# Sign sums made ahead of the down stage, features on partitions in the output product, and the gate's product on GpSimd

## The chip, the cores and the metric

The kernel runs on the 8 cores of one Trainium2 chip, each with its own half of one batch entry. The metric is the device time of the slowest core in microseconds. The engines are TensorE (PE), VectorE (DVE), ScalarE (ACT), GpSimd (POOL) and SyncE (SP), which only issues DMAs; ScalarE and GpSimd issue DMAs too.

## What is computed

From the reference, cut to what matters (s = 4096 tokens, 2048 features, batch 4; float32 in and out):

```python
xn = _layernorm(x, axis=-1)
# linear attention, 16 query heads, 4 key/value heads of 128
sq, sk = elu(q) + 1, elu(k) + 1            # q, k, v = xn @ W.T + b
attn = (sq @ (sk.T @ v)) / (sq @ sk.sum + 1e-6)
s = attn @ Wo.T
# feed-forward with the signs of its weights, 8192 hidden
hidden = relu((xn @ sign(up_w).T) * up_scale)
out = (hidden @ sign(down_w).T) * down_scale * output_scale
x = x + s * silu(out)
```

## The kernel before

Each core has 2048 tokens of its own (T) and computes keys and values for all 4096. The big products run as Strassen-like schemes: 7 block products in place of 8, with sums of the weight blocks and of the activation blocks made by VectorE and GpSimd. The order of the work is written out by hand: every engine has its own program, with semaphores between them, and an engine runs its program strictly in order. SP's program is a list of DMAs with waits; a wait there holds all that stands behind it.

Stage by stage:

1. **Keys and values** (TensorE L454 and L464, 32 subtiles of 128 tokens, until about 323 us). VectorE makes the statistics and, in L758, k + bias; L760 takes the min with 0, ScalarE's L1173 the exponential, L768 the max and the sum. Beside it run the first jobs. A **job** k (32 in all, NJ) reads one block of the down weights, takes its sign (`sign_job`, ScalarE L1151), makes four sums of fp8 signs (`job_sum`, GpSimd L1412) and stores seven blocks into wS (`job_store`, SP L1556). Jobs 0 to 5 (NKV) run here. GpSimd also writes and reads back a small tensor for the bound of the scales (usS), and `scale_bound` uses it at subtile 10.
2. **Pairs** (`pair(g)`, TensorE L540, NPAIR = 40). g = 0 to 7 are the query projection with attention, g = 8 to 39 the up projection. A pair is the seven products p1, p6, p2, p7, p5, p4, p3 of 16 matmuls each. p2 writes into p1's bank and needs ScalarE's `copy_s1` (L1189) first; p4 needs VectorE's `u3` (L823); p3 needs `c22` (L827), ahead of which VectorE makes the weight sums of the next pair (`w_sums`, L780 to L789). ScalarE's order in an up pair: copy_s1, sign of half of the next weights, relu 0, sign of the other half, both halves of `sign_job(job_of(g-1))`, relu 1 to 3. GpSimd's order: `load_w(g+2)`, `job_sum(job_of(g-2), 3)`, `load_job(job_of(g))`, `job_sum(job_of(g-1), 0..2)`. Jobs 6 to 31 are loaded at g = 9 to 34 (`job_of`, J0 = 9). For k >= NKV there is one buffer of signs, so `sign_job(k)` waits until the store of k - 1 has landed (j_out):

```python
if k >= NKV:
    e.wait_ge(j_out[(k - 1) % 2], 16 * ((k - 1) // 2 + 1))
```

3. **The output projection Wo** (TensorE L586, 14 half products, 1329 to 1528 us). It needs Wo loads (`load_wo`, GpSimd L1454). Its result, in tiles of 128 tokens x 512 features, goes to sS in HBM.
4. **The down product** (TensorE L637, from 1528 us). Seven outer products (OUTER: p1, p2, p6, p7, p5, p4, p3) with seven inner ones each (INNER: p1, p2, p6, p7, p5, p4, p3), 49 products of 64 matmuls. The hidden activations are the stationary operand (f16), the signs the moving one (fp8). An inner p2 needs ScalarE's `copy_s` (L1321) of p1. The outer products p2, p5, p4 and p3 each give 16 tiles of output. Their weights come through a ring of five buffers, from wS, or from w2S where a second level of sums is needed.

**The second level of sums** is `l_sums(j)` (GpSimd L1469), 56 of them (NL), four operations each: `l_load` reads a piece of wS, `l_store` writes w2S. Before, j is ordered by outer product (j // 8), so it can start only when all jobs are stored: `l_load` and `l_store` stand in SP's program for j = 0 to 5 (last pairs and Wo) and j >= 20 (down stage, in front of ring loads), and in ScalarE's program for j = 6 to 19, ahead of its down work. GpSimd runs sums 0 to 2 ahead of the Wo loads.

**An output tile** (down stage): VectorE adds the bank to an accumulator into t_g (`down_final`, L1103; for outer p5 L1085 and L1088), multiplies by the down scale (`scale`, L1058), ScalarE takes silu (L1331), VectorE multiplies by the stored attention output (`finish`, L1064), GpSimd adds x (`residual`, L1498) and issues two loads for a later tile (L1491, L1492), ScalarE stores the tile (`y_store`, L1295). t_g has four buffers; the next use waits for the store of the last. For outer p5 GpSimd also makes 12 additions (`add_to_acc`, L1506). ScalarE's order: silu of four tiles, stores of these four, and so on; the copy of the next p1 stands behind the silus of the fourth block.

## Time and profile before

| what | value |
|---|---|
| median of 3 runs | 2395.87 us (2395.53 to 2524.72) |
| the profiled execution's own time | 2385.7 us |
| its span, slowest core (core 5) | 2384.1 us |
| spans of the eight cores | 2355.6 to 2384.1 us |
| mean granted TensorE clock, by core | 0.959 to 0.964 |

All durations below come from the profiled execution on core 5; its span is the time from the first to the last instruction, and its own time is 1.6 us more. The median of the runs is 10 us above it.

### The profile page before, as it was taken

The numbers are of one execution on the slowest core, as the hardware profiler recorded it, in microseconds if no ns is written. First come the engines' busy times: TensorE is split into PE (matmuls) and PEld (weight loads), VectorE is DVE, ScalarE is ACT, GpSimd is POOL, SyncE is SP. The second block draws the span as 40 slices with busy tenths as digits, with TensorE's granted clock in tenths as the row PEclk, the third lists the DMA queues.
The fourth block names the chain that finished last, engine by engine and source line by source line (L and its number), as shares of the span: only waits on it lengthen the run. The fifth ranks groups of instructions, "written<-read, shape, count | busy, mean of one in ns | idle before, by whom it ended". The sixth has DMA issues, their size and how long they took to land.

```text
span 2384.1 us, 30913 instructions; the slowest of 8 cores (2355.6 to 2384.1 us)
## 1 busy us (share of the span) xinstructions
PE 2166.4 (91%) x10432; PEld 991.2 (42%) x10432; DVE 1443.8 (61%) x1641; ACT 720.4 (30%) x707; POOL 1042.5 (44%) x748
## 2 busy tenths in 40 slices
PE   4889999999999999999999899849596898896987
PEld 2445544444444444444444344324242343343433
DVE  3779967776444445454445269623677867558577
ACT  2454335664555555555543200000101000001011
POOL 1341000000344343434334248797778889236244
PEclk8999999999999999999999999979898999998989
DMA  9974323436887888888975978958799687787984
GB/s 189 184 209 163 111 48 98 107 98 155 181 204 183 216 193 216 187 210 193 213 179 167 197 210 287 289 143 252 199 260 291 192 252 202 235 241 211 251 250 139
DMA packets 266601, 465.07 MB, mean 195 GB/s; under 512 B 14528, under 2 KB 194752, under 8 KB 253392
## 3 DMA queue, kind: packets, MB, share of 16 engines
q1 hardware_dynamic: 205568, 307.00, 41.5%
q0 software_dynamic: 33728, 117.53, 27.4%
q10 hardware_dynamic: 27152, 38.58, 5.1%
q8 instruction: 86, 1.41, 0.2%
q14 instruction: 67, 0.55, 0.1%
HBM read 393.85 MB, written 157.29 MB: 231 GB/s over the span
## 4 chain that ended last, share of the span: by engine, by line
PE 61%; DMA 16%; POOL 9%; issue 7%; DVE 3%; SPq 2%; ACT 1%; POOLq 0%; DVEq 0%; ACTq 0%
PE psB L540 17%; PE psA L540 11%; PE psC L540 11%; DMA r<-wS 8%; POOL r L1469 7%; PE psA L637 4%; PE psC L637 3%; PE psB L637 3%; PE ps_v L464 3%; PE ps_k L454 3%; DMA y<-r 2%; DMA r<-wv_cm 2%; PE psM L637 1%; PE psN L637 1%; DMA usS<-r 1%
## 5 line engine op out<-in xcount | busy, mean ns | idle before, releaser
L1469 POOL TENSOR_TENSOR r<-r 128x1024 fp8e4<-128x1024 fp8e4 x224 | 507.4, 2291 | 187.4 <-DMA r<-wS 179.3
L540 PE MATMUL psB<-r 128*128 128x512 f16 x1920 | 437.9, 379 | 0.0
L637 PE MATMUL psA<-r 128*128 128x512 fp8e4 x800 | 196.0, 402 | 108.9 <-ACT r L1321 61.0
L540 PE MATMUL psC<-r 128*128 128x512 f16 x1280 | 291.9, 379 | 0.0
L540 PE MATMUL psA<-r 128*128 128x512 f16 x1280 | 291.9, 379 | 0.0
L1412 POOL TENSOR_TENSOR r<-r 128x1024 fp8e4<-128x1024 fp8e4 x128 | 260.6, 2036 | 63.4 <-ACT r L1151 52.8
L540 PEld LDWEIGHTS psB<-r 128*128 128x128 bf16 x1920 | 187.8, 98 | 225.6
L999 DVE TENSOR_TENSOR r<-r 128x2048 f16<-128x2048 f16 x112 | 225.8, 2082 | 8.1 <-PE psB L637 3.1
L1403 POOL DMA_DIRECT2D r<-dn_pre x64 | 35.4, 556 | 401.6 <-ACT r L1151 314.5
L637 PE MATMUL psC<-r 128*128 128x512 fp8e4 x768 | 180.5, 390 | 32.4 <-ACT r L1321 17.6
L540 PEld LDWEIGHTS psC<-r 128*128 128x128 bf16 x1280 | 125.2, 98 | 150.6
L540 PEld LDWEIGHTS psA<-r 128*128 128x128 bf16 x1280 | 125.0, 98 | 149.6
L637 PE MATMUL psB<-r 128*128 128x512 fp8e4 x800 | 180.7, 379 | 0.0
L637 PEld LDWEIGHTS psA<-r 128*128 128x128 f16 x800 | 81.1, 102 | 217.5 <-issue 134.4
L1236 ACT ACTIVATE r<-r,uscb 128x1024 f16<-128x1024 f32 x96 | 110.3, 1148 | 194.8 <-DVE r L827 184.7
L819 DVE TENSOR_TENSOR r<-psB,r 128x1024 f32<-128x1024 f32 x40 | 49.0, 1225 | 198.1 <-PE psB L540 198.1
L1331 ACT ACTIVATE r<-r,os_bc 128x512 f32<-128x512 f32 x64 | 46.1, 722 | 394.4 <-DVE r L1058 394.4
L1498 POOL TENSOR_TENSOR r<-r 128x512 f32<-128x512 f32 x64 | 84.4, 1319 | 159.9 <-DVE r L1064 159.3
L464 PE MATMUL ps_v<-r 128*128 128x512 bf16 x512 | 120.8, 390 | 16.2 <-DVE r L771 12.7
L1390 POOL DMA_DIRECT2D r<-wq_pre x16 | 8.5, 534 | 289.6 <-PE psC L540 181.1
L1151 ACT ACTIVATE r<-r 128x2048 fp8e4<-128x2048 bf16 x64 | 119.2, 1901 | 46.4 <-DMA wS<-r 39.5
L454 PE MATMUL ps_k<-r 128*128 128x512 bf16 x512 | 120.0, 388 | 14.2 <-DVE r L758 6.8
(183 smaller groups left out, 2815.6 us busy)
## 6 DMA issues: line engine op xcount, KB each, us to landing
r<-hS SPq DMA_DIRECT2D x28, 2048.0 KB, 14.2
r<-wS SPq DMA_DIRECT2D x82, 512.0 KB, 10.8
r<-dn_pre POOLq DMA_DIRECT2D x64, 512.0 KB, 7.7
r<-up_pre POOLq DMA_DIRECT2D x64, 512.0 KB, 7.4
hS<-r SPq DMA_DIRECT2D x32, 1024.0 KB, 7.6
r<-w2S SPq DMA_DIRECT2D x56, 512.0 KB, 8.1
wS<-r SPq DMA_DIRECT2D x26, 896.0 KB, 9.0
w2S<-r SPq DMA_DIRECT2D x42, 512.0 KB, 6.2
```

Source lines behind the costliest of these rows:

```text
L454: mm = e.matmul(ps_k[:, :], xd[:, dc, :], wkb[:, dc * KD:(dc + 1) * KD], start=(dc == 0), stop=(dc == DC - 1))
L464: mm = e.matmul(ps_v[:, :], xd[:, dc, :], wvb[:, dc * KD:(dc + 1) * KD], start=(dc == 0), stop=(dc == DC - 1))
L540: mm = e.matmul(CHAIN[p][:, j * 512:(j + 1) * 512], w[:, c * 128:(c + 1) * 128], x[:, c * 1024 + j * 512:c * 1024 + (j + 1) * 512], start= ...
L637: mm = e.matmul(BK[4 * bank_set(o, p) + b], h[:, col:col + 128], w[:, c * 512:(c + 1) * 512], start=(p in ("p1", "p6", "p5") and hf == 0 a ...
L819: e.tensor_tensor(c_u2, PB[:, :], c_s1, ALU.add).then_inc(u2_s, 1)
L999: e.tensor_tensor(h_slot(o, out)[:, cols], h_slot(o, one)[:, cols], h_slot(o, two)[:, cols], op).then_inc(hs_s, 1)
L1151: e.activation(job_sign(k, 2 * half, 2), job_raw(k, half), AF.Sign, saturate=False).then_inc(jsg_s, 1)
L1236: op = e.activation(hst_of(g, ["a11", "a22", "a12", "a21"][k]), CQ[k], AF.Relu, scale=usc[:, f:f + 1])
L1331: e.activation(t_g[b], t_g[b], AF.Silu, scale=os_bc[:]).then_inc(silu_s, 1)
L1412: e.tensor_tensor(jf(k, out), jf(k, one), jf(k, two), ALU.subtract, saturate=False).then_inc(jt_s, 1)
L1469: e.tensor_tensor(out, one, two, ALU.subtract, saturate=False).then_inc(lt_s, 1)
L1498: e.tensor_tensor(t, t, x_ld[k], ALU.add).then_inc(yadd_s, 1)
```

## The change

The sign sums of the second level are made earlier: l_sums(j) is now ordered by groups of four jobs (j = 7 * group + outer product), so a group can start when its four jobs are stored. 38 of the 56 stand in the pair stage (one per pair for g = 9 to 28, two for g = 29 to 37), three in the Wo stage by SP, 11 by ScalarE ahead of its down work, four behind its second copy. Jobs 6 to 13 move into the query pairs with two sign buffers; jobs 14 to 31 are loaded at g = 9 to 26 and still have one buffer. Sums get a fourth buffer. SP's program of the down stage has no sum DMAs any more.

The Wo and the down product change their operands: weights stationary, activations moving, so features lie on partitions and y and x go through HBM with features first (the host transposes). The down scale then is one value per partition and goes into the silu's scale; `scale` is gone. `finish` is gone from VectorE; GpSimd multiplies and adds. t_g has six buffers. The min of k goes: ScalarE takes exp(k + b - 1) with one added to the bias, and VectorE min and max. `scale_bound` moves from subtile 10 to 15, GpSimd's wait for usS from job 1 to job 3.

```diff
-J0 = 9
+NJQ = 8
+J0 = NQ + 1
...
+LJ = {g: [g - 9] for g in range(9, 29)}
+LJ.update({g: [2 * g - 38, 2 * g - 37] for g in range(29, 38)})
+LUP = 38
+LX = 41
+LACT = 52
+LBUF = [3 if 20 <= j < LUP and j % 2 else 2 for j in range(LX)] + [
+    (j - LX) % 2 for j in range(LX, NL)]
...
         def job_of(g):
-            return g - J0 + NKV if J0 <= g < J0 + NJ - NKV else None
+            if 0 <= g < NJQ:
+                return NKV + g
+            k = g - J0 + NKV + NJQ
+            return k if g >= J0 and k < NJ else None
...
             def sign_job(k, half):
                 if half == 0:
                     e.wait_ge(j_in[k % 2], 32 * (k // 2 + 1))
-                    if k >= NKV:
+                    if k >= NKV + NJQ:
                         e.wait_ge(j_out[(k - 1) % 2], 16 * ((k - 1) // 2 + 1))
-                    elif k >= 2:
+                    if 2 <= k <= NKV + NJQ:
                         e.wait_ge(j_out[k % 2], 16 * (k // 2))
...
             # ScalarE, pairs
+                    if g < NQ:
+                        sign_job(job_of(g - 1), 0)
...
-                if job_of(g - 1) is not None:
+                if g >= NQ and job_of(g - 1) is not None:
                     sign_job(job_of(g - 1), 0)
                     sign_job(job_of(g - 1), 1)
...
             # GpSimd, pairs, behind job_sum(job_of(g - 1), 0..2)
+                for j in LJ.get(g, []):
+                    l_sums(j)
...
             # GpSimd, behind the pairs
-            for j in range(3):
-                l_sums(j)
-            for blk in (0, 1, 3):
-                load_wo(blk)
-            l_sums(3)
-            load_wo(2)
+            for blk in (0, 1, 3, 2):
+                load_wo(blk)
+            for j in range(LUP, NL):
+                l_sums(j)
...
             def residual(n):
-                k, t = n % 4, t_g[n % 4]
+                k, t = n % 4, t_g[n % 6]
+                e.wait_ge(silu_s, n + 1)
+                e.wait_ge(s_in[k], 16 * (n // 4 + 1))
+                e.tensor_tensor(t, t, s_ld[k], ALU.mult).then_inc(gs_s, 1)
+                e.wait_ge(xr_in[k], 16 * (n // 4 + 1))
                 e.wait_ge(gs_s, n + 1)
                 e.tensor_tensor(t, t, x_ld[k], ALU.add).then_inc(yadd_s, 1)
...
             # SP, pairs: l_store of the pair before and l_load of this one
             # between blocks_store(g - 1) and sums_store(g - 1)
+                    for j in LJ.get(g - 1, []):
+                        l_store(j)
+                    for j in LJ.get(g, []):
+                        l_load(j)
...
             # TensorE, down product
-                    col = (hf * 8 + c) * 512 + b * 128
-                    mm = e.matmul(BK[4 * bank_set(o, p) + b], h[:, col:col + 128],
-                                  w[:, c * 512:(c + 1) * 512],
+                    col = (hf * 8 + c) * 512
+                    mm = e.matmul(BK[4 * bank_set(o, p) + b],
+                                  w[:, c * 512 + b * 128:c * 512 + (b + 1) * 128],
+                                  h[:, col:col + 512],
...
             # TensorE, Wo product
-                            hr[k % 4][:, c * 512 + tt * 128:c * 512 + (tt + 1) * 128],
-                            w[:, c * 1024 + piece * 512:c * 1024 + (piece + 1) * 512],
+                            BK[b], w[:, c * 1024 + b * 128:c * 1024 + (b + 1) * 128],
+                            hr[k % 4][:, c * 512:(c + 1) * 512],
...
             # ScalarE, gate
-                e.activation(t_g[b], t_g[b], AF.Silu, scale=os_bc[:]).then_inc(silu_s, 1)
+                e.activation(t_g[n % 6], t_g[n % 6], AF.Silu,
+                             scale=dsc[:, feat:feat + 1]).then_inc(silu_s, 1)
```

## Rows read from the trace of the kernel before

**Rows 1.** The page's busy times: us, share of the span, instructions

```profile
PE 2166.4 (91%) x10432; PEld 991.2 (42%) x10432; DVE 1443.8 (61%) x1641; ACT 720.4 (30%) x707; POOL 1042.5 (44%) x748
```

**Rows 2.** Windows by stage: busy us of each engine, granted clock, DMA share, GB/s

```profile
600.00:1320.00 720.00, 720.00 (x3338) 326.42 (x3336) 339.88 (x385) 365.10 (x259) 295.01 (x228) 1.00 0.82 194
...
1528.00:2372.00 844.00, 702.17 (x3140) 311.12 (x3138) 549.83 (x476) 63.17 (x95) 556.51 (x381) 0.91 0.78 226
```

**Rows 3.** Timeline of TensorE: start us, us, what, idle before it

```profile
130.69 5.53 PE L464 MATMUL ps_v<-r 128*128 128x512 bf16 x16 [10.87 <-DVE r L771]
...
882.39 3.62 PE L540 MATMUL psC<-r 128*128 128x512 f16 x16
...
1329.13 5.36 PE L586 MATMUL psA<-r 128*128 128x512 bf16 x16 [8.00 <-DMA r<-wo_pre]
...
1581.06 5.68 PE L637 MATMUL psA<-r 128*128 128x512 fp8e4 x16 [38.53 <-ACT r L1321]
...
2364.94 7.07 PE L637 MATMUL psB<-r 128*128 128x512 fp8e4 x32
```

**Rows 4.** Waits of TensorE from 1528 to 2385: total us, times, longest

```profile
PE psA L637 <- ACT r L1321: 61.0, 3, 38.5
...
PE psC L637 <- ACT r L1321: 17.6, 1, 17.6
```

**Rows 5.** Timeline of ScalarE and its queue around the first down p2

```profile
1549.24 0.37 ACTq L1288 DMA_DIRECT2D w2S<-r  x1
...
1580.33 1.07 ACT L1321 COPY r<-psA 128x512 f32<-128x512 f32 x2 [220.99 <-issue]
```

**Rows 6.** Timeline of GpSimd in one up pair

```profile
880.35 1.11 POOL L1403 DMA_DIRECT2D r<-dn_pre  x2 [13.66 <-ACT r L1151]
...
888.85 2.02 POOL L1412 TENSOR_TENSOR r<-r 128x1024 fp8e4<-128x1024 fp8e4 x1
```

**Rows 7.** Timeline of ScalarE, signs of jobs, first and last of six

```profile
756.34 3.71 ACT L1151 ACTIVATE r<-r 128x2048 fp8e4<-128x2048 bf16 x2 [1.89 <-DMA wS<-r]
...
876.09 3.71 ACT L1151 ACTIVATE r<-r 128x2048 fp8e4<-128x2048 bf16 x2 [0.78 <-DMA wS<-r]
```

**Rows 8.** DMA issues, pairs and down stage: size, median us to landing

```profile
wS<-r SPq DMA_DIRECT2D x25, 896.0 KB, 9.1
...
y<-r ACTq DMA_DIRECT2D x48, 256.0 KB, 5.6
```

**Rows 9.** Timeline of GpSimd at the end of the pairs

```profile
1301.52 8.80 POOL L1469 TENSOR_TENSOR r<-r 128x1024 fp8e4<-128x1024 fp8e4 x4 [22.98 <-DMA r<-wS]
1310.26 4.28 POOL L1454 DMA_DIRECT2D r<-wo_pre  x8
```

**Rows 10.** Timeline of VectorE, last weight sum and c22 of a pair

```profile
879.27 0.69 DVE L789 TENSOR_TENSOR r<-r 128x1024 bf16<-128x1024 bf16 x1
879.88 1.22 DVE L827 TENSOR_TENSOR r<-psC,r 128x1024 f32<-128x1024 f32 x1
```

**Rows 11.** Timeline of VectorE beside GpSimd's sums

```profile
1305.96 2.49 DVE L801 TENSOR_TENSOR r<-r 128x1024 f16<-128x1024 f16 x1
```

**Rows 12.** Timeline of VectorE, down stage, twelve sums with and without GpSimd

```profile
1932.54 31.57 DVE L999 TENSOR_TENSOR r<-r 128x2048 f16<-128x2048 f16 x12
...
2177.10 16.90 DVE L999 TENSOR_TENSOR r<-r 128x2048 f16<-128x2048 f16 x12
```

**Rows 13.** Timeline of ScalarE in a query pair

```profile
479.06 0.69 ACT L1214 ACTIVATE r<-psN,ceps 128x512 f32<-128x512 f32 x1 [2.33 <-PE psN L512]
...
486.83 0.69 ACT L1214 ACTIVATE r<-psN,ceps 128x512 f32<-128x512 f32 x1 [3.38 <-PE psN L512]
```

**Rows 14.** Timeline of GpSimd, output tiles

```profile
1704.88 1.28 POOL L1498 TENSOR_TENSOR r<-r 128x512 f32<-128x512 f32 x1
...
1707.81 1.28 POOL L1498 TENSOR_TENSOR r<-r 128x512 f32<-128x512 f32 x1
```

**Rows 15.** Timeline of GpSimd, 32 operations of sums beside VectorE's

```profile
1942.42 80.43 POOL L1469 TENSOR_TENSOR r<-r 128x1024 fp8e4<-128x1024 fp8e4 x32 [2.27 <-DMA r<-wS]
```

More of the change, by code:

```diff
@@ L262, in build @@
         kb_s = sem("kb_s")
[L263 removed]
+        bk1_s = sem("bk1_s")
         ke_s = sem("ke_s")
@@ L328, in build @@
         pl_s = sem("pl_s")
-        ds_in = [sem(f"ds_in{i}") for i in range(2)]
         s_in = [sem(f"s_in{i}") for i in range(4)]
@@ L336, in build @@
         yadd_s = sem("yadd_s")
-        y_out = [sem(f"y_out{i}") for i in range(4)]
+        y_out = [sem(f"y_out{i}") for i in range(6)]
         def xn_dst(st):
@@ L409, in l_buf, with l_last, l_before, l_place @@
         def l_buf(j):
-            return 2 if j < LX else (j - LX) % 2
+            return LBUF[j]
         def l_nth(j):
-            return j + 1 if j < LX else (j - LX) // 2 + 1
+            return LBUF[:j + 1].count(LBUF[j])
+        def l_last(buf):
+            return LBUF.count(buf)
+        def l_before(j):
+            return max([q for q in range(j) if LBUF[q] == LBUF[j]], default=None)
+        def l_place(j):
+            return j // 7, j % 7
         def tensor_program(e):
@@ L767, in vector_program @@
                     e.wait_ge(kv_s, st - 1)
-                e.scalar_tensor_tensor(sk_t[p], kb[p], 0.0, ke[p],
-                                       ALU.max, ALU.add).then_inc(sk_s, 1)
+                e.scalar_tensor_tensor(sk_t[p], ke[p], 1.0, kb[p],
+                                       ALU.min, ALU.max).then_inc(sk_s, 1)
                 e.wait_ge(vps_s, st + 1)
@@ L1075, in down_final @@
                     n = EMIT[1][p] * 16 + k * 4 + b if p in EMIT[1] else None
-                    if n is not None and n >= 4:
-                        e.wait_ge(y_out[n % 4], 16 * (n // 4))
+                    if n is not None and n >= 6:
+                        e.wait_ge(y_out[n % 6], 16 * (n // 6))
                     e.wait_ge(mm3_s, 4 * product(o, inner) + b + 1)
@@ L1080, in down_final @@
                         e.wait_ge(*acc_ready(o, 0, b))
-                        e.tensor_tensor(t_g[b], bank, acc3, ALU.add).then_inc(t1_s, 1)
+                        e.tensor_tensor(t_g[n % 6], bank, acc3, ALU.add).then_inc(t1_s, 1)
                         e.tensor_tensor(acc1, bank, acc1, ALU.add).then_inc(fin_s, 1)
@@ L1102, in down_final @@
                         else:
-                            e.tensor_tensor(t_g[b], bank, other, ALU.add).then_inc(t1_s, 1)
-                    if n is not None:
-                        scale(n)
-                        if b >= 1:
-                            finish(n - 1)
-                if p in EMIT[1]:
-                    finish(EMIT[1][p] * 16 + k * 4 + 3)
+                            e.tensor_tensor(t_g[n % 6], bank, other, ALU.add).then_inc(t1_s, 1)
             for o in range(NOUT):
@@ L1350, in scalar_program @@
                     copy_v11()
+                    for j in range(LACT, NL):
+                        l_store(j)
+                        if j + 2 < NL:
+                            l_load(j + 2)
                 if OUTER[o] in EMIT[1]:
@@ L1413, in job_sum, with l_sums @@
                                 saturate=False).then_inc(jt_s, 1)
+            def l_sums(j):
+                raw = l_raw[l_buf(j)].bitcast(FP8).rearrange("p (k c n) -> p k c n", k=2, c=2)
+                y11, y12 = raw[:, 0, :, 0:512], raw[:, 0, :, 512:1024]
+                y21, y22 = raw[:, 1, :, 0:512], raw[:, 1, :, 512:1024]
+                t = l_sum[l_buf(j)].bitcast(FP8).rearrange("p (t c n) -> p t c n", t=4, c=2)
+                t1, t2, t3, t4 = [t[:, i, :, :] for i in range(4)]
+                e.wait_ge(l_in[l_buf(j)], 16 * l_nth(j))
+                if l_nth(j) >= 2:
+                    e.wait_ge(l_out[l_buf(j)], 16 * (l_nth(j) - 1))
+                if l_buf(j) == 3 and l_nth(j) == 1:
+                    e.wait_ge(j_out[1], 16 * (NJ // 2))
+                for i, (out, one, two) in enumerate([(t1, y12, y11), (t3, y22, y12),
+                                                     (t2, y22, t1), (t4, y21, t2)]):
+                    if i >= 2:
+                        e.wait_ge(lt_s, 4 * j + [None, None, 1, 3][i])
+                    e.tensor_tensor(out, one, two, ALU.subtract, saturate=False).then_inc(lt_s, 1)
             for k in range(NKV):
```

230 lines of the change are left out of this document (100 added, 130 removed).

## Prediction

> **What bounds the kernel now.** I read the busy shares first: TensorE works 91% of the span, nothing else passes 61% [rows 1]. So a change gains only where TensorE waits, and loses wherever it makes TensorE wait. The windows by stage say where that is: the up projection (pairs g = 8 to 39) has no gap at all, 720 of 720 us, while the down stage is busy for 702 of 844 us [rows 2]. A down product is 64 matmuls; 16 of them take 3.45 us, so the 49 products need 49 x 13.81 = 677 us. The stage has 844 - 702 = 142 us of gaps, and 25 us go to matmuls at the lower of the two clock levels behind the gaps (granted clock 0.91 on average; the first 16 after a gap take 5.68 where others take 3.62 [rows 3]: 2.1 us each time). TensorE's waits there name ScalarE's copy of p1 above all (61.0 and 17.6 us) [rows 4], and ScalarE is late because its queue holds stores that wait for GpSimd's sign sums: the store of sum 16 leaves at 1549.2, three more follow, and only at 1580.3 comes the copy that p2 needs [rows 5]. The question is whether the sums, moved into the pair stage, stay hidden there.
>
> **The pair stage: 38 of the 56 sums move here.** A pair takes 24.17 us. I added up a loop that the change lengthens. For a job k (sign of a down weight block) ScalarE signs; GpSimd then issues the next load, makes three sums, issues a weight load in the next iteration, makes the fourth; SP stores; and the sign of job k+1 waits for that store to land, since one buffer serves all jobs from k = 14. From rows: sign 3.71 (876.09 to 879.80), GpSimd 880.35 to 890.87 [rows 6, 7], store landing 9.1 [rows 8]: together 23.9. The starts of six signs, 756.34 to 876.09, are 119.75/5 = 23.95 us apart, those that waited for the store [rows 7]. The loop is thus as long as the pair, which is why TensorE doesn't feel it.
> The change puts l_sums(j), four GpSimd operations, between the third and the fourth sum of the job: they stand last in iteration g, the fourth sum in iteration g+1. Four alone are 4 x 2.02 = 8.1 [rows 6]; four took 8.80 us [rows 9] with three VectorE sums of two SBUF operands between them, 0.24 more for each, and four such in a loop give 1.0. Loop: 23.95 + 8.1 + 1.0 = 33.0 us. From below it is 30.5 (no conflict, and a store that lands in 7.5 because less is moved per microsecond), from above 35.5 (rival 2). ScalarE is in order: after the sign come three relus (3 x 1.15) and the copy that frees p1's bank, so a late sign delays TensorE once a slack is used up. That slack: p2 can start when p6 ends, 892.8 in this pair (p3's start at 882.39 and three products on [rows 3]); less the copy (1.0), the relus and the sign (3.71) the sign may start at 884.5 and starts at 876.09: 8.4 us. Signs with this wait run from g = 10 to 27, 17 intervals: 17 x (33.0 - 24.17) - 8.4 = **+142 us**.
> From g = 29 to 37 no jobs are left but there are two sums per pair, 16 to 18 us of GpSimd in 24.17. The weight sums of VectorE (four of 0.69) stand ahead of c22, which ends at 879.88 + 1.22 = 881.1 [rows 10]; p3 starts at 882.4 [rows 3], a slack of 1.3 us. Beside GpSimd's sums the same kind of operation took 2.49 instead of 0.69 [rows 11]. If three of the four meet one, c22 comes 3 x 1.8 = 5.4 later, 4.1 past the slack, and now and then the fourth too: 4.5 for nine pairs = **+40 us** (0 if they miss each other; 9 x (4 x 1.8 - 1.3) = 53 if all meet).
> Twelve VectorE sums of 128x2048 took 31.57 us while GpSimd worked and 16.90 while it had none [rows 12]. The Trainium skill, SBUF — State Buffer, Who interferes with whom, has a rule for it: a VectorE instruction with two SBUF inputs and a GpSimd one that reads SBUF hold a shared port each for its whole instruction and block the other. It speaks against this change, and the trace agrees in kind, not in size: by the rule the twelve could wait 2.01 each, 12 x (1.41 + 2.01) = 41 us, where the row has 31.57. Taken whole it would make c22 4 x 2.01 late, 6.7 past the slack, 61 us for nine pairs, and the sum 21 us longer.
>
> **The query stage.** Eight jobs (k = 6 to 13) move to g = 0 to 7. ScalarE's two signs of 1.9 us go into gaps of 2.33 and 3.38 us [rows 13], so they are nearly hidden; their GpSimd sums fall beside VectorE's work. No row shows it; by the 1.8 us above, one or two conflicts per pair that reach TensorE would be 2.5 us, 20 in eight pairs. Bounds 0 and 20, I take **+6**, nearer to the gaps that fit.
>
> **The start.** VectorE's min of k is dropped (off TensorE's path), and the wait for the scale bound's transfer moves later on GpSimd. One gap of 10.87 us stands there [rows 3]; its last cause is a job store that landed late on full queues, which the change helps only indirectly: 0 to -13 us, I take **-8**.
>
> **Entry of the Wo product.** GpSimd issues its weights at 1310.3, behind a sign sum begun at 1301.5 [rows 9]; TensorE then waits 8.00 us and runs 1.7 slower [rows 3]. Now nothing stands ahead: **-13** with two small VectorE stalls of the stage (bounds -15 and -8).
>
> **The down stage.** 18 sums are left for the Wo stage. The new sum 51, ScalarE's last before the copy, has the place in the chain of the old 16, whose store left at 1549.2 [rows 5], 7 us after p1's end (1581.06 - 38.53 [rows 3]); the wait for the fourth Wo block is gone ahead of it, and I take 4 us of gap and ramp instead of 38.5. Ring loads and w2S loads no longer sit behind waits for sums. Per output tile GpSimd now does a multiply and an add (nearest row: 1.28) and two issues: row 1704.88 to 1707.81 is 2.92 for one add [rows 14], so a tile is 2.92 + 1.28 and half a microsecond from the one to the other = 4.7, four are 18.9 against 13.8 of a product; but 16 tiles are 75 of an outer step's 97 us, and six buffers carry the lag. One place fails: in the outer product p5 GpSimd also makes 12 additions; counted from inner p5's end its block 1 ends at 22 (four additions to 3, then 18.9) and block 2 at 46 (additions 6, then 18.9); ScalarE stands in block 2's stores so long, then come four silus (3), and the copy of the next p1 is due at 41.4: 8.4 + 2.1 of ramp remain of the 17.6 [rows 4]. With 5 for strays, 20 of 167 stay: **-147** (bounds -100 and -157). The matmul's operands change places (fp8 stationary, f16 moving). The up stage has f16 moving at the same 3.45 per 16: cost 0; bounds -5 and +5.
> VectorE loses two operations per tile (scale and product); they gain nothing by themselves, beyond what stands above.
>
> **The tail.** Now 2384.1 - 2372.0 = 12.1 us [rows 3]. In the last outer product GpSimd starts block 1 3.4 us before inner p5's end and ends block 2 after 2 x 18.9, 6.8 us past TensorE's end (27.6); the last four tiles, without loads, are 3.1 each, 12.4, a silu 0.8, and a store lands in 5.6 [rows 8]: a tail of 25.6, **+13.5** (bounds 0 and 20).
>
> **Sum**, on the profiled execution's own 2385.7: -8 + 6 + 142 + 40 - 13 - 147 + 13.5 = +33.5, 2419.2. The median of the runs is 2395.87, 0.43% above the profiled execution; by the same ratio 2429 us. What is won in the down stage is spent in the pair stage.
>
> **The rivals.**
> 1. The pair stage hides the sums: were the job store's landing not in the loop, GpSimd's idle (295 busy of 720 us) would be enough. Then 142 goes and 40 becomes 20: 2257, or 2267 us, faster. For it: GpSimd idles 14 us per pair. Against it: just that idle is the wait for the sign which the loop makes. It holds if the loop stays below about 24.7. Chance 0.15.
> 2. The shared port decides, slower: seven GpSimd sums in each loop stretched to 2.51 (80.43 us for 32 beside VectorE's sums [rows 15]) make it 35.5: 17 x 11.35 - 8.4 = 185; 53 in the late pairs; 20 in the query stage. 2385.7 - 8 + 20 + 185 + 53 - 13 - 147 + 13.5 = 2489, or 2500 us. It decides from about 1.5 us more loop than I took. Against it: VectorE's sums often fall where GpSimd waits. Chance 0.28.
> 3. GpSimd, at 4.7 us per tile or more, bounds the output steps: the gaps that the output path makes today stay (the copy's three beside the first: 61.0 - 38.5 + 17.6 = 40.1 [rows 4], with 2.1 of ramp each, less the 10.5 already taken), +36: 2455, or 2466 us. It decides above 6 us a tile. Chance 0.10.
> The forecast has the rest, 0.47.
>
> **How the numbers follow.** The low end is the forecast with loop 30.5 (99), late pairs 10 and no query cost: 2336, 2346 scaled, and a little more: 2335. The high end is rival 2 and a little more, 2510. Rival 1 lies outside. Faster by over 2% (below 2348): rival 1 and the edge, 0.18; slower by over 2% (above 2444): rivals 2 and 3 without their lower parts, with the forecast's upper part, 0.40; within 2%, which is about what a measurement of this kernel can tell from no change, 0.42.
>
> **What would show it.** Right: signs of the jobs some 33 us apart for g = 10 to 27, each with a wait for the store; TensorE gaps of 5 to 9 us before p2 in the up pairs, named ScalarE's copy; no gap of 38 us at the first down p2; a down stage near 697 us; a tail near 25 us. Wrong: a gapless pair stage (rival 1), pairs above 35 us (rival 2), gaps before p2 in outer products 5 and 6 (rival 3).

## The result, and the profile after

The changed kernel takes 2546.89 us (median of four runs, 2545.37 to 2548.78) where the kernel before takes 2397.7: ratio 1.0626, 95% interval 1.0605 to 1.0647. One of the four runs of the kernel before fell into a slower state (2524.72 us) and is left out of the ratio. The changed kernel is slower by 6%, where 2429 us and "within 2%" was forecast, outside the range of 2335 to 2510.

I cut each core's span at its first matmul of every stage (the timeline of TensorE, core by core) and took the median of the eight cores, in us:

| stage | before | after | difference | forecast |
|---|---|---|---|---|
| keys and values, up to the first pair | 318.8 | 330.1 | +11.3 | -8 |
| pairs, up to the first Wo matmul | 1003.6 | 1262.4 | +258.8 | +178 (6 + 142 + 40, less some 10 of the Wo entry) |
| Wo product | 198.2 | 204.5 | +6.3 | -3 (the rest of the 13) |
| down stage | 837.4 | 719.0 | -118.4 | -147 |
| tail | 12.1 | 16.2 | +4.1 | +13.5 |

The pairs by period (from one of ScalarE's copies of p1 to the next, median of the cores): g = 0 to 10 take 339.3 us for 296.5, +42.8; g = 10 to 27 take 603.9 for 435.1, +168.8; g = 28 to 38 take 320.9 for 265.9, +55.0 (11, 18 and 11 periods); the gap ahead of Wo gives 7.8 back.

The page's busy times (as [rows 1]), of its slowest core:

```profile
PE 2250.2 (88%) x10432; PEld 1007.1 (40%) x10432; DVE 1475.3 (58%) x1483; ACT 713.6 (28%) x707; POOL 1126.8 (44%) x796
```

TensorE's waits over the whole span: what, total us, times, longest.

```profile
PE psC L566 <- DVE r L854: 97.6, 25, 5.2
PE psA L566 <- ACT r L1202: 41.2, 16, 4.4
PE psB L566 <- DVE r L850: 24.7, 21, 6.7
...
PE psM L547 <- DVE r L891: 16.1, 6, 4.7
PE psC L661 <- ACT r L1341: 12.8, 1, 12.8
```

L566 is the matmul of the pairs, L854 VectorE's c22, L850 its u3, L1202 ScalarE's copy of p1. Before, TensorE waited 61.0 us for the copy in the down stage [rows 4] and for nothing in the up pairs [rows 2]. Now the waits stand in the pairs, mostly for VectorE, and not in the late pairs alone: from us 700 to 1290, where the loop stands, they are 69.2 us for c22, 40.6 for the copy and 17.2 for u3.

**The loop of the up pairs.** ScalarE's signs of jobs (L1161), timeline, as [rows 7]:

```profile
907.98 3.71 ACT L1161 ACTIVATE r<-r 128x2048 fp8e4<-128x2048 bf16 x2 [19.72 <-DMA wS<-r]
942.99 3.71 ACT L1161 ACTIVATE r<-r 128x2048 fp8e4<-128x2048 bf16 x2 [20.40 <-DMA wS<-r]
```

and GpSimd between them, as [rows 6]:

```profile
912.23 1.11 POOL L1429 DMA_DIRECT2D r<-dn_pre  x2 [13.88 <-ACT r L1161]
913.35 6.59 POOL L1438 TENSOR_TENSOR r<-r 128x1024 fp8e4<-128x1024 fp8e4 x3
919.90 9.70 POOL L1456 TENSOR_TENSOR r<-r 128x1024 fp8e4<-128x1024 fp8e4 x4
929.54 1.10 POOL L1416 DMA_DIRECT2D r<-up_pre  x2
930.65 2.02 POOL L1438 TENSOR_TENSOR r<-r 128x1024 fp8e4<-128x1024 fp8e4 x1
```

The circle can be added up: sign 3.71, 0.54 to GpSimd, load 1.11, three sums 6.59, the moved four (L1456) 9.70, weight load 1.10, fourth sum 2.02, and 10.3 from its end at 932.67 to the next sign, which waited for the store: 35.0, the distance of the signs. Sixteen signs from 729.91 to 1254.08 are 34.94 apart.

**The query pairs.** GpSimd, VectorE and TensorE, timelines:

```profile
447.13 1.11 POOL L1429 DMA_DIRECT2D r<-dn_pre  x2 [20.60 <-ACT r L1161]
448.25 7.13 POOL L1438 TENSOR_TENSOR r<-r 128x1024 fp8e4<-128x1024 fp8e4 x3
455.32 1.10 POOL L1416 DMA_DIRECT2D r<-wq_pre  x2
```

```profile
434.10 0.69 DVE L807 TENSOR_TENSOR r<-r 128x1024 bf16<-128x1024 bf16 x1 [4.23 <-DMA r<-wq_pre]
```

```profile
437.93 0.38 PE L547 MATMUL psM<-r,kvb 128*128 128x512 bf16 x1 [3.25 <-DVE r L891]
```

The load of the next weights (L1416) stands behind a job load and three sums that wait 20.6 us for ScalarE's sign; it leaves 0.7 us behind the copy of p1 (454.66), where the kernel before issued it 3.5 us ahead of that copy. VectorE's weight sums (L807) wait for it, and TensorE for VectorE.

**The late pairs.** VectorE, timeline, as [rows 10]:

```profile
1444.13 1.21 DVE L850 TENSOR_TENSOR r<-psB,r 128x1024 f32<-128x1024 f32 x1
1445.27 1.36 DVE L807 TENSOR_TENSOR r<-r 128x1024 bf16<-128x1024 bf16 x1
1446.73 2.31 DVE L810 TENSOR_TENSOR r<-r 128x1024 bf16<-128x1024 bf16 x1
1449.14 2.31 DVE L813 TENSOR_TENSOR r<-r 128x1024 bf16<-128x1024 bf16 x1
1451.55 0.69 DVE L816 TENSOR_TENSOR r<-r 128x1024 bf16<-128x1024 bf16 x1
1452.16 1.22 DVE L854 TENSOR_TENSOR r<-psC,r 128x1024 f32<-128x1024 f32 x1
```

Beside GpSimd's sums a VectorE sum of two SBUF operands takes 2.31 and not 0.69 us, and c22 (the last row) comes late. A sum with one operand in PSUM takes 1.21 as ever. GpSimd at that time, eight sums in a row:

```profile
1432.41 18.49 POOL L1456 TENSOR_TENSOR r<-r 128x1024 fp8e4<-128x1024 fp8e4 x8 [10.76 <-DMA r<-wS]
```

**Wo, down stage and tail.** TensorE, timeline, as [rows 3]:

```profile
1605.49 3.61 PE L611 MATMUL psA<-r 128*128 128x512 bf16 x16 [3.00 <-ACT r L1249]
1657.66 5.62 PE L611 MATMUL psA<-r 128*128 128x512 bf16 x16 [10.56 <-DMA r<-aS]
...
1833.97 6.20 PE L661 MATMUL psA<-r 128*128 128x512 f16 x16 [8.39 <-ACT r L1341]
...
2341.30 5.14 PE L661 MATMUL psC<-r 128*128 128x512 f16 x16 [12.76 <-ACT r L1341]
```

The entry of Wo waits 3.0 us where it waited 8.0, but 52 us later TensorE waits 10.6 for a block of the stored activations. The gap of 38.5 at the first down p2 is 8.4 now.

### The profile page after: what moved, and what is told of

It reads as the page before. It is cut to its first block, busy times and chain, and to the rows that moved or that the text cites. A ratio compares the mean times of both kernels' runs of the same rounds, so it can differ in the third digit from the quotient of the medians.

```text
span 2546.8 us, 30719 instructions; the slowest of 8 cores (2513.3 to 2546.8 us)
## 1 busy us (share of the span) xinstructions
PE 2250.2 (88%) x10432; PEld 1007.1 (40%) x10432; DVE 1475.3 (58%) x1483; ACT 713.6 (28%) x707; POOL 1126.8 (44%) x796
## 4 chain that ended last, share of the span: by engine, by line
PE 40%; DMA 21%; POOL 19%; issue 11%; DVE 4%; ACT 3%; SPq 1%; POOLq 0%; ACTq 0%; DVEq 0%
POOL r L1456 10%; DMA r<-wS 9%; PE psA L661 6%; DMA hS<-r 5%; POOL r L1438 5%; PE psB L661 5%; PE psC L661 5%; PE ps_k L480 5%; PE ps_v L490 5%; PE psC L566 3%; PE psB L566 3%; PE psM L661 2%; PE psN L661 2%; DMA r<-wq_pre 2%; PE psA L566 2%
## 5 line engine op out<-in xcount | busy, mean ns | idle before, releaser
L1456 POOL TENSOR_TENSOR r<-r 128x1024 fp8e4<-128x1024 fp8e4 x224 | 510.7, 2301 | 235.7 <-DMA r<-wS 227.7
L566 PE MATMUL psB<-r 128*128 128x512 f16 x1920 | 448.1, 385 | 29.9 <-DVE r L850 24.7
L566 PE MATMUL psC<-r 128*128 128x512 f16 x1280 | 334.0, 418 | 97.6 <-DVE r L854 97.6
L566 PE MATMUL psA<-r 128*128 128x512 f16 x1280 | 302.8, 389 | 41.2 <-ACT r L1202 41.2
L1438 POOL TENSOR_TENSOR r<-r 128x1024 fp8e4<-128x1024 fp8e4 x128 | 269.6, 2106 | 113.6 <-ACT r L1161 103.1
L566 PEld LDWEIGHTS psB<-r 128*128 128x128 bf16 x1920 | 188.2, 99 | 267.8 <-issue 54.1
L566 PEld LDWEIGHTS psC<-r 128*128 128x128 bf16 x1280 | 133.6, 106 | 285.2 <-issue 165.8
L1161 ACT ACTIVATE r<-r 128x2048 fp8e4<-128x2048 bf16 x64 | 119.8, 1900 | 327.5 <-DMA wS<-r 326.4
L566 PEld LDWEIGHTS psA<-r 128*128 128x128 bf16 x1280 | 126.6, 100 | 202.9 <-issue 63.3
L661 PE MATMUL psA<-r 128*128 128x512 f16 x800 | 185.6, 386 | 21.8 <-DMA r<-wS 9.1
L661 PE MATMUL psC<-r 128*128 128x512 f16 x768 | 175.1, 381 | 12.8 <-ACT r L1341 12.8
L661 PE MATMUL psB<-r 128*128 128x512 f16 x800 | 180.7, 379 | 0.0
L1028 DVE TENSOR_TENSOR r<-r 128x2048 f16<-128x2048 f16 x112 | 170.3, 1588 | 12.1 <-PE psM L661 8.1
L854 DVE TENSOR_TENSOR r<-psC,r 128x1024 f32<-128x1024 f32 x64 | 78.1, 1220 | 128.8 <-PE psC L566 128.8
L480 PE MATMUL ps_k<-r 128*128 128x512 bf16 x512 | 131.2, 415 | 13.5 <-DMA r<-wk_cm 7.6
L1352 ACT ACTIVATE r<-r,dsc 128x512 f32<-128x512 f32 x64 | 44.9, 719 | 333.8 <-DVE r L1119 167.1
L490 PE MATMUL ps_v<-r 128*128 128x512 bf16 x512 | 130.1, 412 | 5.6 <-DMA r<-wv_cm 5.6
L661 PEld LDWEIGHTS psA<-r 128*128 128x128 fp8e4 x800 | 79.1, 99 | 121.1 <-issue 30.7
```

The lines of the kernel that those rows point to most:

```text
L480: mm = e.matmul(ps_k[:, :], xd[:, dc, :], wkb[:, dc * KD:(dc + 1) * KD], start=(dc == 0), stop=(dc == DC - 1))
L490: mm = e.matmul(ps_v[:, :], xd[:, dc, :], wvb[:, dc * KD:(dc + 1) * KD], start=(dc == 0), stop=(dc == DC - 1))
L566: mm = e.matmul(CHAIN[p][:, j * 512:(j + 1) * 512], w[:, c * 128:(c + 1) * 128], x[:, c * 1024 + j * 512:c * 1024 + (j + 1) * 512], start= ...
L661: mm = e.matmul(BK[4 * bank_set(o, p) + b], w[:, c * 512 + b * 128:c * 512 + (b + 1) * 128], h[:, col:col + 512], start=(p in ("p1", "p6", ...
L854: return e.tensor_tensor(c, bank[:, :], c, ALU.add)
L1028: e.tensor_tensor(h_slot(o, out)[:, cols], h_slot(o, one)[:, cols], h_slot(o, two)[:, cols], op).then_inc(hs_s, 1)
```

## The experiments

Stage times below are medians of the eight cores, as in the table. All edits are to the changed kernel unless another is named. The start (keys and values) took 314.1 to 337.5 us in the fourteen programs run here, most of which have the same code there, so whole times are compared with some care and stages by themselves.

**1. The fourth sum first.**

```diff
-                if job_of(g - 2) is not None:
+                if 2 <= g <= NQ and job_of(g - 2) is not None:
                     job_sum(job_of(g - 2), 3)
...
-                    for i in range(3):
+                    for i in range(4 if g >= NQ else 3):
                         job_sum(job_of(g - 1), i)
```

> The fourth sum of each job from g = 9 on stands right behind the other three, ahead of l_sums, so the job's store leaves before the four moved sums. Theory (the loop sign, sums, l_sums, store, landing sets the 34.9 us of the up pairs g = 10 to 27): the loop loses the 9.7 us of l_sums and the weight load, 3.8 + 1.1 + 8.6 + 10.4 = 24 us; what is left over 24.2 is contention of seven GpSimd sums with VectorE, which I put at 1 to 4 us: pairs 25 to 28, whole 2547 - 17 x (34.9 - 26.7) = about 2408 (2385 to 2430). Rival (the port between VectorE and GpSimd sets the period, whatever the order): the pairs stay above 33 and the whole above 2515.

2434.53 us (before on the same chip 2392.67). Pairs 1262.4 to 1133.9; g = 10 to 27 take 486.1 for 603.9, 27.0 each. All of GpSimd's sums are still there; what stood between sign and store is shorter. The new order also moved the sums against VectorE's, though: VectorE's eight sums of a pair lost 8.9 us to GpSimd in the changed kernel and lose 3.3 here (what they take over 0.69 each, g = 10 to 27, median of the cores). So this run alone does not part the loop from the shared port. Two readings do: in the changed kernel every sign from the second on waits for a store and the circle above adds up to the distance of the signs, and the late pairs, with eight sums beside VectorE and no loop, take some 30 us and not 35. The loop set the time of these pairs; how much of the gain of 6.5 us per pair is fewer meetings was not separated. The slowest core is 45 us above the median one (16 in the changed kernel), so the whole ends 5 us above the expected range.

**2. Query sums behind the weight load.**

```diff
                 if job_of(g - 2) is not None:
-                    job_sum(job_of(g - 2), 3)
+                    for i in range(0 if g <= NQ + 1 else 3, 4):
+                        job_sum(job_of(g - 2), i)
...
-                if job_of(g - 1) is not None:
+                if g > NQ and job_of(g - 1) is not None:
```

> Only in the query stage: the sums of a job stand behind the next weight load instead of ahead of it, so no load of w waits for ScalarE's sign. Theory (the weight load that left 4 us late and landed 10.7 later is what stretches the query pairs from 27.3 to 31 to 35): the nine periods sum falls from 291 to about 260, the whole by 25 to 35 us, to about 2517. Rival (the sums themselves slow VectorE through the shared port): under 8 us of change, 2540 to 2550.

g = 0 to 10: 312.7 us for 339.3, 26.6 less; the profiled run's slowest core 2513.7. The late weight load was 27 of the 43 us. Periods of 29.5 stay where the kernel before has 27.8.

**3. The wait for the scale bound.** GpSimd's wait for usm_out back at k = 1.

> GpSimd's wait for the transfer of the scale bound stands at k = 1 again, ahead of the first job's sums, as in the kernel before. Theory (without it the first job store leaves 14 us earlier into full queues, the sign of the fourth job waits for it 20 us and not 14, and TensorE's gap grows from 10.9 to 16.3 with a second one of 9.7): the stage of keys and values falls by about 11 us in the median of the cores, 330 to 319, the whole to about 2536. Rival (the new order of VectorE and ScalarE in this stage, the min that is gone and the exp that waits for sk_s, costs it): the stage stays within 3 us of 330.

337.5 us for the start, 2563.65 for the whole: no gain. What the theory read was real in that execution, on core 5 of the changed kernel:

```profile
131.99 6.01 PE L490 MATMUL ps_v<-r 128*128 128x512 bf16 x16 [16.26 <-DVE r L798]
176.75 5.82 PE L490 MATMUL ps_v<-r 128*128 128x512 bf16 x16 [9.70 <-DVE r L798]
```

On core 5 of this run the first gap is 4.1 us and the second is gone, and the stage is no shorter. The stage's granted clock differs: its median over the cores is 0.875 here, 0.927 in the changed kernel and 0.946 in the kernel before. The two cores of the changed kernel that ran the start below 0.89 had the smallest gaps too (19 and 24 us in all, 33 to 48 on the others), so the smaller gap can't be laid to the edit. Cores of like clock (0.927 to 0.938) took 322.6 and 331.1 us here and 325.2 to 333.7 in the changed kernel: the theory has no support. The scatter goes with that clock: nine kernels with the changed kernel's start had medians of 0.937 to 0.952 and took 314.1 to 324.3 us, one at 0.931 took 323.0, and the three at 0.909 to 0.927 took 327.6 to 330.1. The +11.3 of the start can't be laid to an edit.

**4. Short sums in the late pairs.** l_sums for 20 <= j < 38 on 16 columns of each row, the rest of the blocks not computed.

> The four operations of each moved sum j = 20 to 37 (pairs g = 29 to 37) work on 16 columns per row instead of 512; the rest of each block is left as it was. Order, waits, loads and stores stay. Theory (GpSimd's eight sums per pair meet VectorE's w_sums and h_sums and make c22 and u3 late): the late pairs fall from 29.5 to 24.2 to 25, the whole by 40 to 50 us, to about 2502. Rival (the loads and stores of w2S blocks, or their waits in SP's queue, delay the h stores and weight loads): the late pairs stay above 28, the whole above 2535.

2494.95 us; g = 28 to 38 take 271.6 for 320.9, each of the last nine 24.2. The transfers and waits, all still there, cost nothing here; GpSimd's time does.

**5 and 6. Short sums in both kernels.** The same edit, from the second use of each buffer on, in the kernel before and in the changed one. Most of the w2S blocks' content is left out.

> The kernel before, with the sums of the w2S blocks on 16 columns instead of 512 from the second use of each buffer on (53 of 56; the rest of each block is left as it was). Theory (the down stage's gaps come from the sums in GpSimd's and ScalarE's queues, not from the output path): its 837 us fall to 700 to 730, the median core's 2372 to about 2250. Rival (the output tiles' own path, VectorE's two products and four buffers, holds TensorE): the stage stays above 760. The number also says what of the 118 us that the changed kernel gained there the move alone could give.

> The changed kernel with all of these sums on 16 columns from the second use of a buffer on; every order, wait, load and store stays. Theory (what costs in the pair stage is GpSimd's time in the loop and its meeting with VectorE, not the added transfers): the loop is 3.8 + 1.1 + 8.6 + 10.4 and some issue, 24.2 to 25.5 us in pairs 10 to 27, the late pairs 24.2, the query pairs stay at 31 to 35; the pair stage falls from 1262 to 1050 to 1065, the down stage by up to 12. Rival (the extra transfers and their places in SP's queue stretch the loop): pairs 10 to 27 stay above 28.

Before: the down stage falls from 837.4 to 757.5, less than expected and at the edge of the rival. After: pairs 1096.7, down stage 711.2. So of the down stage's 126 us between 837.4 and 711.2, the time of the sums is 80 and everything else in the change is 46. Not all of the 46 is the output path: the shortened kernel before keeps the sums' loads and stores in this stage, and TensorE still waits 16.9 us there for w2S blocks (mean of the cores), of which nothing is left in the changed kernel. The 18 sums still there cost 719.0 - 711.2 = 8. In g = 10 to 27 the periods are 27.1, between the two expectations: two signs of this run,

```profile
917.20 3.71 ACT L1161 ACTIVATE r<-r 128x2048 fp8e4<-128x2048 bf16 x2 [13.35 <-DMA wS<-r]
...
944.65 3.71 ACT L1161 ACTIVATE r<-r 128x2048 fp8e4<-128x2048 bf16 x2 [10.21 <-DMA wS<-r]
```

are 27.45 apart, and the circle of above gives that, with 2.33 us for four short operations:

```profile
929.11 2.33 POOL L1458 TENSOR_TENSOR r<-r 128x32 fp8e4<-128x32 fp8e4 x4
```

**7. Both orders.** The edits of 1 and 2 together.

> The changed kernel with both orders at once: the job's fourth sum ahead of l_sums, and in the query stage the sums behind the weight load. If the two costs are separate they add: pairs 1134 - 22 = 1112, the median core 2388 - 22 = 2366, the slowest about 2385, within 1% of the kernel before (ratio 0.985 to 1.005). If the query pairs' time only moves into the next wait: nothing beyond the first order, ratio above 1.005.

Ratio to the kernel before 1.0084 (1.0048 to 1.012); pairs 1116.9. The two gains add nearly in full, but with the late pairs' cost left the kernel is still not faster.

**8 and 9. Another moment for the late sums.** In 8, on top of 7, a wait of GpSimd ahead of l_sums; in 9, SP's stores and loads of these blocks moved too, and the copy of p1 set ahead of the last silus behind outer p5.

```diff
+                if 29 <= g < 38:
+                    e.wait_ge(ws_s, 4 * (g + 2))
                 for j in LJ.get(g, []):
                     l_sums(j)
```

> As the last, and in pairs g = 29 to 37 GpSimd waits for VectorE's w_sums of the next pair before it starts its eight sums, so that they fall into the 14 us in which VectorE has only sums with one SBUF input. Theory (only the meeting of two-input sums of VectorE with GpSimd's sums costs, 1.62 us each, and only ahead of c22 and u3): the late pairs fall from 30 to 24.5 to 26, the whole by 35 to 45 us against the last, the slowest core near 2345, ratio to the kernel before 0.97 to 0.985. Rival (any time of GpSimd beside VectorE costs, or the later weight load does): the late pairs stay above 28 and the ratio within 0.01 of the last one's.

> In the run before this one GpSimd never waited for w_sums: its sums began when the wS block landed, 8 us after a load that SP held behind the blocks store, at the moment the first h_sums began. Now, for g from 29, SP stores and loads these blocks behind the a11 store, some 10 us earlier, and the wait for the next pair's w_sums stays. Also, after outer product p5, ScalarE copies the next p1 before its last four silus. Theory (the phase decides: sums begun right behind w_sums meet only two h_sums, 3.2 us against a slack of 2.8): late pairs 24.2 to 26, the pair stage 35 to 45 us below 1122. Rival (eight sums of GpSimd cost 5.6 us in a pair wherever they stand): late pairs stay above 28. For the copy: TensorE's gap behind outer p5 falls from 12.8 to 3 to 6 us, the down stage by 7 to 10 below 718; rival (VectorE's additions or the stores of block 2 are as late as the silus): gap above 9. Whole, if both hold: slowest core about 2345, ratio 0.975 to 0.987.

Ratios 1.0005 (0.9971 to 1.0039) and 1.006 (1.0035 to 1.0085); the late pairs stay near 30 in both. Neither tested the theory: GpSimd waited 10 to 12 us a pair for a block to land, not for w_sums. The copy of 9 shows a stall that only changes its name. TensorE:

```profile
2180.25 3.61 PE L661 MATMUL psC<-r 128*128 128x512 f16 x16 [3.48 <-ACT r L1341]
2205.97 5.29 PE L661 MATMUL psA<-r 128*128 128x512 f16 x16 [11.75 <-DVE r L1028]
```

The gap behind p5 fell from 12.8 to 3.5, and the next one grew from 1.9 to 11.8: the down stage is 716.7 for 718.7. VectorE, and GpSimd at that time:

```profile
2180.46 6.64 DVE L1104 TENSOR_TENSOR r<-r 128x512 f32<-128x512 f32 x1 [0.17 <-DVE r L1101]
2187.02 20.85 DVE L1028 TENSOR_TENSOR r<-r 128x2048 f16<-128x2048 f16 x12
```

```profile
2180.51 4.93 POOL L1537 TENSOR_TENSOR r<-r 128x512 f32<-128x512 f32 x4
2185.41 1.15 POOL L1526 TENSOR_TENSOR r<-r 128x512 f32<-128x512 f32 x1
```

VectorE's queue, with the twelve sums for p2 behind this output tile, was as late as ScalarE's.

**10. Query sums short.** On top of 2, the four sums of jobs 8 to 13 on 32 columns; the rest of them left out.

> The second kernel of this study (query sums behind the weight load) with the four sums of jobs 8 to 13 on 32 columns instead of 1024; the rest of their blocks is left as it was. Theory (the 1.7 us per query pair that were left are VectorE's two-input instructions, sq above all, held by GpSimd's sums): periods of pairs 3 to 6 fall from 29.5 to 27.8 to 28.3. Rival (ScalarE's two signs do not fit into its gaps after all): they stay above 29.

g = 0 to 10: 309.9 us for 312.7, periods 3 to 6 at 27.9, 29.6, 29.6 and 29.9. The periods say that the sums are not what is left; the waits say more. In pairs 3 to 6 of experiment 2 TensorE waits 4.4 us (mean of the cores, 1.1 per pair), nearly all for VectorE's L879, an operation with both operands in SBUF that takes 3.34 us beside a GpSimd sum and 1.22 elsewhere. Experiment 2, core 0:

```profile
460.74 3.34 DVE L879 SCALAR_TENSOR_TENSOR r<-r 128x1024 bf16<-128x1024 f32 x1
464.33 0.38 PE L538 MATMUL psN<-r,ksbc 128*128 128x512 bf16 x1 [1.10 <-DVE r L879]
```

With the short sums this wait is gone, but a weight load lands late in its place (VectorE's L807 waits 6.2 us for it in these four pairs, for 1.5 in experiment 2), and TensorE waits 3.1. This run, core 4:

```profile
473.18 0.69 DVE L807 TENSOR_TENSOR r<-r 128x1024 bf16<-128x1024 bf16 x1 [3.19 <-DMA r<-wq_pre]
477.00 0.38 PE L547 MATMUL psM<-r,kvb 128*128 128x512 bf16 x1 [2.21 <-DVE r L891]
```

So the theory's wait is real, and taking it away gained nothing as another ended last. No wait of TensorE in these pairs names ScalarE, so the rival is not shown either.

**11. The job's load behind its sums**, on top of 9.

> As the last, and for jobs from g = 11 on the next job's load stands behind the four sums and not ahead of them, so that the sums, and with them the store, start 1.1 us after less. Theory (the store loop, now 26 us with its landing, still sets pairs 10 to 27): 1.1 us less in each, 12 to 20 us over the stage. Rival (what is left there is the meeting of GpSimd's and VectorE's sums): less than 5 us, or a loss where the later load lands behind the store.

Ratio 1.0025 (1.0006 to 1.0045), g = 10 to 27 485.3 for 483.8: nothing gained. The store's landing grew by more than the load gave, and GpSimd's sums now stand closer together: one VectorE sum of 128x1024 took 7.08 us beside them (L828 at 785.59, core 3), where 9 has none above 3.1. The rows of DMA issues (KB, median us to landing), us 720 to 1170 of core 3, of 9 and then of 11:

```profile
wS<-r SPq DMA_DIRECT2D x14, 896.0 KB, 12.1
```

```profile
wS<-r SPq DMA_DIRECT2D x15, 896.0 KB, 14.5
```

**12. The late blocks by ScalarE**, on top of 7 and with the wait of 8: ScalarE issues their stores and loads behind its second sign_w.

> Both orders again, without the copy's new place. In the two runs before that wanted another phase the wS blocks still landed 8 to 11 us behind w_sums, as SP's queue holds their loads behind stores, so the phase was never moved. Now ScalarE issues, for g from 29, the stores and loads of these blocks behind its second sign_w, some 13 us ahead of the end of w_sums, and GpSimd's wait for the next pair's w_sums is what ends last. Theory (the meeting of two-input sums costs, and only ahead of u3 and c22): w_sums take 0.69 each again, two of four h_sums up to 2.5; late pairs 24.2 to 26, the pair stage 35 to 45 us below 1117 to 1122, the slowest core near 2345, ratio 0.975 to 0.99. Rival (eight sums of GpSimd cost 5.6 us in a pair wherever they stand): late pairs above 28, ratio 1.0 to 1.01.

Ratio 0.9965 (0.9935 to 0.9995), late pairs still near 30. The blocks land late again. ScalarE's queue, then GpSimd:

```profile
1310.85 10.03 ACTq L1167 DMA_DIRECT2D w2S<-r  x2
1320.96 1.59 ACTq L1160 DMA_DIRECT2D r<-wS  x2
```

```profile
1332.52 18.00 POOL L1464 TENSOR_TENSOR r<-r 128x1024 fp8e4<-128x1024 fp8e4 x8 [11.03 <-DMA r<-wS]
```

Both loads stand behind the second store, which waits for the second block's sums.

**13. Store, load, store, load**, on top of 12.

```diff
-                    for j in LJ.get(g - 1, []):
-                        l_store(j)
-                    for j in LJ.get(g, []):
-                        l_load(j)
+                    for i in range(2):
+                        for j in LJ.get(g - 1, [])[i:i + 1]:
+                            l_store(j)
+                        for j in LJ.get(g, [])[i:i + 1]:
+                            l_load(j)
```

> As the last, but ScalarE issues store, load, store, load and not two stores and then two loads, so that the first block's load leaves 10 us earlier, with the sums of the second block still running. In the last run both loads left behind the second store, landed 12.5 us later, and the sums began 11 us behind w_sums again. Theory (phase: 18 us of sums begun right behind w_sums meet two h_sums at most): GpSimd's waits for these blocks end in a wait for w_sums, w_sums at 0.69 each, u3 on time or 0.5 late, late pairs 24.2 to 26, the pair stage 35 to 45 us below 1115, ratio 0.98 to 0.99. Rival (the amount: eight sums cost 5.6 us in a pair wherever they stand): late pairs above 28, ratio 0.993 or more.

2347.8 us, ratio 0.9822 (0.9789 to 0.9855). GpSimd and VectorE, timelines:

```profile
1301.10 16.39 POOL L1465 TENSOR_TENSOR r<-r 128x1024 fp8e4<-128x1024 fp8e4 x8 [4.69 <-DVE r L816]
```

```profile
1320.06 1.22 DVE L850 TENSOR_TENSOR r<-psB,r 128x1024 f32<-128x1024 f32 x1
1321.20 0.68 DVE L807 TENSOR_TENSOR r<-r 128x1024 bf16<-128x1024 bf16 x1
...
1323.57 0.69 DVE L816 TENSOR_TENSOR r<-r 128x1024 bf16<-128x1024 bf16 x1
```

GpSimd now waits mostly for w_sums (L816), the eight sums take 16.4 us and not 18.0, the next w_sums 0.69 each, and the late pairs 24.2: g = 28 to 38 in 267.8 us for 319.0. VectorE's sums of a late pair lose 3.5 us to GpSimd where they lost 8.3 in 12, and none of it ahead of c22. The same eight sums in the same pair cost 5.7 us or nearly nothing, by where they begin. This version computes all that the changed kernel does and is faster than both kernels, by 1.8% than the one before.

**14. The first moved sums short.** The expectation names the wrong base: the kernel is 13, with l_sums for 2 <= j < 20 on 16 columns and the rest left out; the one to compare is 1062.8 us of pairs.

> The kernel of the last run but one with the moved sums j = 2 to 19 (pairs g = 11 to 28) on 16 columns, the rest of their blocks left as it was. Theory (the 2.7 us by which pairs 10 to 27 still pass 24.2 are these sums meeting VectorE's): periods 24.2 to 24.6, the stage of pairs 40 to 48 us below 1115. Rival (the store loop, sign 3.8, load 1.6, sums 8.5, landing of 10 to 12, is itself 24 to 27 and sets them): less than 20 us.

g = 10 to 27: 483.8 us for 483.0 (the pairs as a whole 1070.8). The theory falls: without these meetings the pairs are no shorter. It was not wrong in what TensorE waits for. VectorE's sums lose 0.7 us per pair here and 3.3 in 13, and TensorE's waits for c22 fall from 21.9 to 2.0 us over the eighteen pairs (means of the cores), but those for u3 rise from 14.7 to 31.9. What makes u3 late is the first of VectorE's sums of the activations, L826, which waits for a store of the pair before to land in hS. This run, core 0:

```profile
788.21 0.69 DVE L826 TENSOR_TENSOR r<-r 128x1024 f16<-128x1024 f16 x1 [5.30 <-DMA hS<-r]
```

That wait is 74.6 us over these pairs here, 41.2 in 13, 5.0 in the changed kernel and none in the kernel before. By the kernel's text this is a second circle (these sums, their store by SP, its landing, the sums of the next pair), and no experiment tried it.

## Why the prediction was wrong

**The step that failed: the query stage.** "ScalarE's two signs of 1.9 us go into gaps [...] so they are nearly hidden" priced the signs and the port and gave +6, at most 20; it is +42.8. It did not ask what the moved instructions stand ahead of in GpSimd's queue. The load of the next weights stands there, behind a job load and sums that wait for ScalarE: 26.6 us by experiment 2. The other 16 stay open in part. With the load in time TensorE's waits name VectorE's L879 beside GpSimd's sums, 1.1 of the 1.7 us per pair, a meeting for which the forecast had +6 in all; but shortening the sums gave no time back (experiment 10), as a late weight load took the place. That the signs did not fit is not shown: no wait of TensorE names them.

**The loop of g = 10 to 27.** The mechanism was right, confirmed by experiment 1, its size small by a fifth: 33.0 us were forecast, 34.9 measured; +142 against +168.8. The four moved sums take 9.7 where 9.1 was taken, and the store lands in 10.3 where [rows 8] had 9.1. Rival 2 gave a loop of 35.5 and comes nearest in number, but only in part by the cause it named: it stretched the seven sums to 2.51 us each, and they took 2.33 (6.59 and 9.70 for seven) where the forecast had 2.20; the landing is the rest. On the fall to 27.0 in experiment 1 see there: VectorE met fewer sums too.

**Where TensorE waits.** Only in part as forecast: 41.2 us before p2 for ScalarE's copy, but 97.6 and 24.7 for VectorE's c22 and u3. In the loop's pairs, where the prediction looked for the copy alone, c22 takes 69.2 us against the copy's 40.6: VectorE's sums there lose 8.9 us per pair to GpSimd, which the forecast had left out of these pairs.

**The late pairs.** Right in kind, +55.0 for +40. I expected three or four meetings per pair at 1.8 us, in w_sums alone; there are five to six of eight, mostly at 1.62 and 7.9 us per pair in all, as the 18 us of sums lie over h_sums too. It was put down as a price of the number of sums; experiment 13 shows it to be a price of their moment. The Trainium skill, SBUF — State Buffer, Who interferes with whom, bears on it: only the port pair that VectorE and GpSimd share is contended. The trace agrees in that instructions with a PSUM operand kept their 1.21 us; 1.62 for a meeting is less than a whole GpSimd sum of 2.02.

**The start.** -8 forecast, +11.3 measured. The scatter of this stage is larger than both, and goes with the granted clock (experiment 3); what set that clock from one execution to the next is open.

**The entry of Wo.** -13 forecast. The gap went, 7.8 us, but the four weight blocks now leave together and the aS block that TensorE needs 52 us later comes 10.6 late. The wait took the place of the one removed; that the four blocks delay it was read from the trace and not tried.

**The down stage.** -147 forecast, -118.4 measured, right in kind (experiments 5 and 6). On the profiled cores 22 us of the difference are gaps that I made too small: 8.4 at the first p2 for 4 with its ramp, 12.8 behind outer p5 for 8.4, 9.1 for wS and 2.4 for hS blocks where 5 "for strays" stood, and the lower clock level behind each. The reason given for the second, ScalarE in the stores ahead of the silus, was right, but experiment 9 shows that VectorE would be late all the same.

**The tail.** +13.5 forecast, +4.1 measured: a tile takes GpSimd 4.24 and not 4.7 us, the last four 2.5 and not 3.1.

```profile
2525.41 1.17 POOL L1520 TENSOR_TENSOR r<-r 128x512 f32<-128x512 f32 x1
...
2529.66 1.17 POOL L1520 TENSOR_TENSOR r<-r 128x512 f32<-128x512 f32 x1
...
2538.93 1.15 POOL L1520 TENSOR_TENSOR r<-r 128x512 f32<-128x512 f32 x1
...
2541.45 1.15 POOL L1520 TENSOR_TENSOR r<-r 128x512 f32<-128x512 f32 x1
```

So the 129 us between forecast and result are, each rounded, 37 in the query stage, 27 in the loop, 15 in the late pairs, 19 in the start, 12 at Wo, 29 in the down stage, less 9 in the tail.

**A slip in the range.** The low end as described (loop 30.5, late pairs 10, no query cost) adds up to 2340 us, 2350 scaled, and not to 2336 and 2346. It does not touch the verdict: the result lies above the high end of 2510, by 37 us.

**Still open.** Pairs 10 to 27 take 26.8 us in the best version. Taking away the moved sums' time (14) or 1.1 us of the loop (11) gave nothing. Two circles are longer there than in the kernel before: the job store lands in 12 to 14.5 us, for 9.1, and VectorE's L826 waits for a store to hS, 2.3 us per pair, for none. Why these transfers land late was not settled.

## What to carry to other kernels

Moved work has to be followed in every queue that it enters: add up each circle that it lengthens (here sign, sums, store, landing), and list what it now stands ahead of (here a weight load of TensorE's next pair). Work put between a result and the store of that result cost its full time once the circle was the longest; with the same work behind that store a pair took 27.0 us and not 33.5 (24.2 in the kernel before). Where GpSimd and VectorE sums of SBUF operands must share a pair, the moment decides: start them where VectorE works from PSUM, and look at which transfer really releases them, since a wait that never ends last moves nothing. For the same reason a shortening that gains nothing does not show that its term cost nothing: look at which wait took its place (experiments 3, 10 and 14).

## What the hardware showed that I had not expected

One VectorE addition of 128x512 took 6.64 us, ten times its 0.69, beside five GpSimd instructions in a row (2180.51 to 2186.56, experiment 9); it ended 0.5 us after they had. It took 4.97 at the same place of the changed kernel. Beside GpSimd sums of 2.02 us most meetings were single, 1.62 each, but not all: 7.08 us in experiment 11. Cutting a GpSimd sum from 1024 to 32 elements per row left 0.26 us of its 2.02 in some places (1.03 for four, experiment 14) and 0.58 in others (2.33 for four, experiments 6 and 14) for the same shape; every one above 0.65 us in these two runs ran beside a VectorE instruction. And the start of one and the same code took 314 to 330 us from one execution to another, without an edit near it, with the longer times at the lower granted clock.
